# Four-block cross-attention stack: a new order of steps at the start of block 0, zero fills by memset, and moved steps in the memory and sign blocks

## Chip, cores and metric

One core of a Trainium2 chip runs the whole program in one launch. The metric is device time in microseconds (us) of that core. TensorE (PE) multiplies matrices, VectorE (DVE), ScalarE (ACT) and GpSimd (POOL) work on vectors, and SyncE (SP) only issues DMAs. POOL issues DMAs too, from a queue of its own.

## The reference

`x` is 4 batches of 256 tokens by 256 channels, the context 4 batches of 512 tokens by 256 channels. Four layers follow one another, each with an attention over the context and a feed-forward network:

```
x = x + tanh(g_xattn[i]) * xattn_i(layernorm(x), ctx, mask)
x = x + tanh(g_ffn[i])   * ffn_i(layernorm(x))            # i = 0..3
```

- `xattn_0`: 16 heads of 16 channels, masked softmax, with Wq, Wk, Wv, Wo and biases. `xattn_1` (the memory block): no weights, one head of 256 channels, the context is key and value: `softmax(x @ c.T / 16) @ c`. `xattn_2`: 16 heads, int8 fake quantisation of x, Wq, the output and Wp. `xattn_3`: 16 heads, rms-normalised queries and keys, two softmaxes (257 image keys and 255 text keys).
- `ffn_0`, `ffn_1`, `ffn_3`: a shared expert and routed experts (top 2 of 8, top 2 of 8, top 6 of 16). `ffn_2` (the sign block): `relu(x @ sign(Wup).T * s1) @ sign(Wdown).T * s2`.

## The kernel before

All matrices are fp32. `passes` (L652) makes one product of three: high by high, low by high and high by low parts, so most tensors have a `_hi` and a `_lo` twin: ACT rounds the high part out of PSUM or out of the raw load, DVE (or POOL) subtracts it for the low part.

Blocks 0, 2 and 3 go batch by batch through the same steps, named by short keys: `ln` (statistics of x), `xt`/`xe` (x turned on PE, evacuated), `kt`/`ke` (keys computed, evacuated), `kw` (keys written to a scratch tensor in memory by SP), `q`/`qe`/`qw` (the same of the queries), `kr`/`qr` (both read back by POOL into the score layout, in two phases), `v`/`ve` (values), `sc` (scores of one group of a head on PE), exp on ACT (`probs`, L1107 and L1109), `cl` (clip on DVE, L1516), and the product with the values (`values`, L961). In block 3 the keys are normalised on DVE (`kn`, L1343) and turned by PE (`tk`, `tq`, L864). In blocks 2 and 3 a first stretch of scores gives the row maxima (`nmx`, L1422 to L1425), which go through memory (`maxima_out`) and come back as a row of the query stack.

`order(blk)` sorts the steps by numbers: `r + early` from the tables PREP and FIRST_SHIFT, or a number in FIRST_PLACES. Each engine executes its steps in that order. `LEADS` lists steps of the next block that are done inside the feed-forward network before it, by tile; `HOOKS` does the same for closing adds ("add") and extra weight work ("extra"). A function in the table `between` runs behind the named step.

A query stack holds, for each head, only that head's 16 channels; the other partitions must be zero. Block 0's stacks are filled by memset at the start. For blocks 2 and 3 `clear_other_heads` copies zeros from memory with two 512 KB DMAs per stack, in three places: inside ffn 1 (`queries_cleared`), at the start of block 2 and of block 3 (`clear_second`). A score matmul waits for the reads (`d_r..`), the constants (`d_au..`) and the zeros.

In the memory block DVE does `statistics(b)` and `normalize(b)` (xn, L2400), POOL the root and `cn_lo` (L2377, one 128x1024 subtraction for batch 2 and one for batch 3).

## Time and profile before

| what | value |
|---|---|
| median of 3 runs | 1081.18 us (1081.12 to 1086.29) |
| profiled execution | 1080.25 us |
| its span, first to last instruction | 1078.4 us |
| mean granted TensorE clock | 0.968 of full |
| busy PE, DVE, ACT, POOL | 91%, 68%, 54%, 37% |

The sum of a change is made against the profiled execution, 1080.25 us; the median lies 0.93 us above it. A row of the timeline gives the start, the duration, engine, line and operation, how many instructions are merged (x), and in brackets how long the engine idled before and what ended the idling.

### The profile page before, as it was taken

How to read it: one execution, taken by the hardware profiler on the slowest of the kernel's cores; microseconds unless marked ns; L12 is line 12 of the kernel's file. 1: busy time of each engine (PE TensorE's matmuls, PEld its weight loads, DVE VectorE, ACT ScalarE, POOL GpSimd, SP SyncE). 2: the span in 40 equal slices, each digit the busy share in tenths (PEclk: the TensorE clock that was granted, in tenths of full speed). 3: DMA queues.
4: the chain of work that ended last, by engine and by line, in shares of the span. 5: the costliest groups of instructions: out<-in, count | busy, mean ns of one | idle time of the engine just before them, and what ended most of it. 6: DMA issues, size and time to landing. Idle time of an engine off the chain costs nothing.

```text
span 1078.4 us, 18023 instructions
## 1 busy us (share of the span) xinstructions
PE 978.7 (91%) x6408; PEld 745.1 (69%) x6408; DVE 729.5 (68%) x1635; ACT 583.4 (54%) x1129; POOL 402.4 (37%) x524
## 2 busy tenths in 40 slices
PE   3899879899989999879999887899999999999998
PEld 2656548787777878555664776566555588888887
DVE  6467775748888658768987776877676265545444
ACT  3688765444445544146668552355655645545553
POOL 5525414446414445413313234332210244444452
PEclk9899999999999999879999989799999899999999
DMA  6946805464532577955521639562511344555553
GB/s 180 258 94 146 192 19 162 141 190 144 140 128 55 152 149 196 204 90 111 142 49 52 137 108 173 112 142 57 123 36 48 87 127 128 168 145 176 160 154 106
DMA packets 82547, 139.68 MB, mean 130 GB/s; under 512 B 11661, under 2 KB 40614, under 8 KB 79642
## 3 DMA queue, kind: packets, MB, share of 16 engines
q1 hardware_dynamic: 71034, 101.93, 32.1%
q0 software_dynamic: 11424, 36.60, 20.0%
q8 instruction: 52, 0.85, 0.4%
q14 instruction: 37, 0.30, 0.1%
HBM read 116.56 MB, written 22.97 MB: 129 GB/s over the span
## 4 chain that ended last, share of the span: by engine, by line
PE 67%; DVE 15%; DMA 5%; ACT 5%; issue 4%; POOL 3%; SPq 1%; DVEq 0%; ACTq 0%; POOLq 0%
PE psum L652 42%; PE psum L961 8%; PE psum L921 6%; PE psum L935 5%; ACT probs L1107 2%; DVE nmx L1422 1%; DMA maxima_out<-nm_st 1%; DMA ff_raw<-in_ff 1%; PE psum L880 1%; DVE nmx L1423 1%; PE psum L759 1%; DMA weights_out<-combine 1%; DVE probs L1516 1%; POOL keys L1170 1%; DVE nmx L1425 1%
## 5 line engine op out<-in xcount | busy, mean ns | idle before, releaser
L1109 ACT ACTIVATE probs<-psum 128x512 f32<-128x512 f32 x256 | 144.5, 597 | 84.9 <-PE psum L921 81.6
L652 PE MATMUL psum<-ff_xh,ff_wh 128*128 128x512 f32 x424 | 171.3, 404 | 8.0 <-POOL ff_wl L2028 7.1
L921 PE MATMUL psum<-queries,keys 128*128 128x512 f32 x384 | 157.7, 441 | 16.6 <-ACT probs L1107 6.2
L652 PE MATMUL psum<-ff_xh,ff_wl 128*128 128x512 f32 x392 | 153.9, 393 | 0.0
L2028 POOL TENSOR_TENSOR ff_wl<-ff_raw,ff_wh 128x512 fp32r<-128x512 f32 x89 | 115.0, 1292 | 98.6 <-ACT ff_wh L1957 98.6
L652 PE MATMUL psum<-ff_wh,ff_hh 128*128 128x256 f32 x456 | 128.6, 286 | 7.3 <-DVE ff_hl L2092 7.2
L935 PE MATMUL psum<-keys,queries 128*128 128x512 f32 x256 | 115.7, 471 | 15.8 <-issue 6.3
L652 PE MATMUL psum<-ff_wh,ff_hl 128*128 128x256 f32 x456 | 128.1, 285 | 0.0
L2077 DVE TENSOR_TENSOR psum<-ff_s,psum 128x512 f32<-128x512 f32 x98 | 68.2, 695 | 82.1 <-PE psum L652 80.9
L961 PE MATMUL psum<-probs,values 128*32 128x256 f32 x1664 | 112.6, 394 | 3.4 <-DVE probs L1516 3.2
L2033 POOL TENSOR_TENSOR ff_wl<-ff_raw,ff_wh 128x256 fp32r<-128x256 f32 x89 | 67.1, 754 | 122.4 <-ACT ff_wh L1965 122.3
L921 PEld LDWEIGHTS psum<-queries,keys 128*128 128x128 f32 x384 | 71.1, 194 | 58.5 <-ACT probs L1109 20.4
L652 PE MATMUL psum<-ff_wl,ff_hh 128*128 128x256 f32 x392 | 111.1, 283 | 0.0
L2072 DVE TENSOR_TENSOR ff_s<-psum,ff_w 128x512 f32<-128x512 f32 x98 | 67.3, 687 | 45.9 <-DMA ff_w<-weights_out 15.5
L1957 ACT ACTIVATE ff_wh<-ff_raw 128x512 fp32r<-128x512 f32 x89 | 56.1, 630 | 77.8 <-PE psum L652 59.8
L652 PEld LDWEIGHTS psum<-ff_xh,ff_wh 128*128 128x128 f32 x424 | 80.5, 190 | 25.4 <-POOL ff_wl L2028 10.0
L652 PEld LDWEIGHTS psum<-ff_wh,ff_hh 128*128 128x128 f32 x456 | 87.6, 192 | 14.7 <-issue 9.8
L2092 DVE TENSOR_TENSOR ff_hl<-psum,ff_hh 128x512 fp32r<-128x512 f32 x98 | 67.5, 689 | 38.4 <-ACT ff_hh L1945 37.4
L935 PEld LDWEIGHTS psum<-keys,queries 128*128 128x128 f32 x256 | 50.4, 200 | 61.2 <-DVE nmx L1423 22.6
L1425 DVE TENSOR_REDUCE nmx<-psum 128x1 f32<-128x512 f32 x128 | 81.0, 684 | 17.3 <-PE psum L935 16.6
L1107 ACT ACTIVATE probs<-psum,aug 128x512 f32<-128x512 f32 x128 | 80.2, 693 | 20.5 <-PE psum L921 20.2
L652 PEld LDWEIGHTS psum<-ff_wh,ff_hl 128*128 128x128 f32 x456 | 87.8, 192 | 0.6
(276 smaller groups left out, 2164.8 us busy)
## 6 DMA issues: line engine op xcount, KB each, us to landing
ff_w<-weights_out SPq DMA_DIRECT2D x94, 256.0 KB
ff_raw<-in_ff SPq DMA_DIRECT2D x89, 256.0 KB, 4.0
ff_raw<-in_ff SPq DMA_DIRECT2D x102, 128.0 KB, 2.1
keys_out<-keys_turned SPq DMA_DIRECT2D x24, 512.0 KB, 3.7
keys<-keys_out POOLq DMA_DIRECT2D x48, 256.0 KB, 5.1
queries_out<-queries_turned SPq DMA_DIRECT2D x24, 256.0 KB, 3.2
keys<-keys_out POOLq DMA_DIRECT2D x48, 128.0 KB, 5.3
queries<-queries_out POOLq DMA_DIRECT2D x32, 192.0 KB, 5.8
```

What stands on the lines that cost most here:

```text
L652: last = eng.matmul(dst, lhs[i](k), rhs[j](k), start=start and n == 0, stop=stop and n == groups * len(pairs) - 1, skip_group_check=True)
L921: then(eng.matmul(dst, kst[buf(c)][:, pair, kt * P:(kt + 1) * P], qst[buf(c)][:, :, pair, :], start=True, stop=True, skip_group_check=True ...
L935: then(eng.matmul(bank(st), qst[buf(b)][:, m, pair, qt * P:(qt + 1) * P], kst[buf(b)][:, pair, :], start=True, stop=True), "mx_full")
L961: last = eng.matmul(psum[32 * j:32 * j + 32, SUM_BANK, col:col + S], values[:, c % 2, slot, h * VW:h * VW + 32], probs[:, n % 3, i, j, :], ...
L1107: ins = eng.activation(dst, src, ACT.Exp, scale=SCALE, bias=aug0[:, KT * c + kt:KT * c + kt + 1])
L1109: ins = eng.activation(dst, src, ACT.Exp, scale=SCALE)
L1425: ins = eng.tensor_reduce(at_(0), bank(st), AX.X, ALU.max, negate=True)
L2028: then(eng.tensor_tensor(wl_up(n, 0, 2 * D), raw(n)[:, 0:2 * D], wh(n, 0, 2 * D).bitcast(F32), ALU.subtract), "f_w1r")
L2033: then(eng.tensor_tensor(wl_down(n), raw(n)[:, BD:BD + D], wh(n, BD, BD + D).bitcast(F32), ALU.subtract), "f_w2r")
L2072: then(eng.tensor_tensor(ff_s[:, slot, :], psum[:, GATE_BANKS[slot], :], ff_w[s][:, :], ALU.mult), "f_sw")
L2077: then(eng.tensor_tensor(product(slot), ff_s[:, slot, :], product(slot), ALU.mult), "f_hm")
L2092: then(eng.tensor_tensor(ff_hl[:, slot, :], whole, ff_hh[:, slot, :].bitcast(F32), ALU.subtract), "f_hr")
```

## The change

It has four parts.

1. **Start.** PE runs 40 matmuls of 128x256 (`WARM_UP`) on constant rows before its first real work; their result is overwritten. DVE sets these rows ahead of its memset of a query stack. SP loads the first context and x ahead of the small constants. `FIRST_PLACES[0]` writes out the order of block 0's first steps: x of batch 0 is turned before the keys, batch 0's keys and queries are written and read back before batch 1's work, batch 0's values stand behind batch 1's queries, and batch 1's values inside the scores. SP waits, behind the write of batch 0's queries, until the reads of phase 0 have landed, and loads the contexts and x of batches 2 and 3 and Wo behind batch 1's writes.
2. **Memory block.** `cn_lo` goes in 8 pieces of 128x256; statistics and normalisation of batch 3 stand one tile earlier; the wait `c_xt` moves from statistics to normalize.
3. **Zeros.** `zero_queries` fills a whole stack by four POOL memsets of 128x1024, each waited for, in the same three places. The 1 MB of DMA per place and its semaphores go.
4. **Sign block and block 3.** The add of tiles 2 and 3 moves from tile 13 to 14, DVE's `kk` (kn) of batch 0 from tile 13 to 12, POOL's first read of the keys is led at tile 13, and the split of Wo (one CAST and one subtraction on POOL) moves out of the sign block to behind a step of block 3.

```diff
+WARM_UP = 40
...
-         7: [("turn", 1), ("halves", 1)], 8: [("extra", 0)], 9: [("add", 0, (0, 1))], 13: [("add", 0, (2, 3)), ("extra", 1)]},
+         7: [("turn", 1), ("halves", 1)], 8: [("extra", 0)], 9: [("add", 0, (0, 1))], 14: [("add", 0, (2, 3))]},
...
-         12: [("q", 0), ("tk", 0, 1), ("sq", 0, 2), ("ms", 0, 2), ("te", 0, 1), ("kw", 0)],
-         13: [("kk", 0, 2), ("tq", 0), ("qe", 0), ("qw", 0)], 14: [("ln", 1)]}}
+         12: [("q", 0), ("tk", 0, 1), ("sq", 0, 2), ("ms", 0, 2), ("te", 0, 1), ("kw", 0), ("kk", 0, 2)],
+         13: [("tq", 0), ("qe", 0), ("qw", 0), ("kr", 0, 0)], 14: [("ln", 1)]}}
...
+FIRST_PLACES = {0: {("ln", 0): -40, ("lm", 0): -39, ("xt", 0): -38.5, ("xe", 0): -38, ("kt", 0, 0): -37, ("kt", 0, 1): -36.9,
...
+        ("v", 1, 0): 16.2, ("ve", 1, 0): 17.2, ("v", 1, 1): 20.2, ("ve", 1, 1): 22.2},
...
-    def clear_other_heads(eng, i):
+    def zero_queries(eng, stack):
         for m in range(2):
-            r = 64 * (1 - m)
-            eng.dma_start(qst[i][r:r + 64, m, :, :].rearrange("p j c -> p (j c)"),
-                          a["zeros"].to_broadcast([64, NP * S])).then_inc(sems[f"d_zero{i}"], 16)
+            for pairs in (slice(0, JJ), slice(JJ, NP)):
+                then(eng.memset(stack[:, m, pairs, :].bitcast(F32), 0.0), "q_zeroed")
+                zeroed[0] += 1
+                eng.wait_ge(sems["q_zeroed"], zeroed[0])
...
-                then(eng.tensor_tensor(cn_lo[:, b % 2], cn_raw[:, b % 2], cn_hi[:, b % 2].bitcast(F32),
-                                       ALU.subtract), "c_cnl")
+                for kt in range(KT):
+                    ins = eng.tensor_tensor(cn_lo[:, b % 2, kt], cn_raw[:, b % 2, kt],
+                                            cn_hi[:, b % 2, kt].bitcast(F32), ALU.subtract)
+                then(ins, "c_cnl")
...
-                if i in (0, 2):
-                    statistics(i // 2 + 2)
-                elif i in (1, 3):
-                    normalize(i // 2 + 2)
+                if i in (1, 2):
+                    normalize(i + 1)
+                if i in (0, 1):
+                    statistics(i + 2)
...
-        heads(0, ff[0][5], {("qw", 0): rest, ("qw", 1): more, ("qw", 3): rows_of_queries}).main()
+        heads(0, ff[0][5], {("qw", 0): lambda: eng.wait_ge(sems["d_r10"], 16 * 8), ("qw", 1): lambda: (rest(), more()), ("qw", 3): rows_of_queries}).main()
...
-        heads0 = attend[0][1](eng, {("qe", 0): values_matrix, ("sc", 0, 3): others, ("sc", 0, 7): last,
+        heads0 = attend[0][1](eng, {("xe", 0): lambda: context(1), ("qe", 0): lambda: w_part(WV), ("xe", 1): biases,
+                                    ("sc", 0, 9): others, ("sc", 0, 13): last,
...
+        eng.wait_ge(sems["ones_done"], 4)
+        for _ in range(WARM_UP):
+            eng.matmul(psum[:, SCORE_BANKS[0][2], 0:2 * P], half_rows[:, 0, :], half_rows[:, :, :].rearrange("p h c -> p (h c)"),
+                       start=True, stop=True, skip_group_check=True)
```

SP's queue in block 0, before, from the write of batch 0's keys on (`ct_raw_123` and `ct_raw_124` are the contexts of batches 2 and 3, `w_raw` is Wo):

```order
L1570 DMA keys_out<-keys_turned 128x2x512 x2
L1570 DMA queries_out<-queries_turned 128x2x256 x2
L2536 DMA ct_raw_123<-in_ctx_t 128x2x512
L2536 DMA x<-in_x 128x2x256
L2536 DMA ct_raw_124<-in_ctx_t 128x2x512
L2536 DMA x<-in_x 128x2x256
L2536 DMA w_raw<-in_w 128x512
L1570 DMA keys_out<-keys_turned 128x2x512 x2
```

and in the changed kernel at the same place:

```order
L1578 DMA keys_out<-keys_turned 128x2x512 x2
L1578 DMA queries_out<-queries_turned 128x2x256 x2
L1578 DMA keys_out<-keys_turned 128x2x512 x2
L1578 DMA queries_out<-queries_turned 128x2x256 x2
L2546 DMA ct_raw_123<-in_ctx_t 128x2x512
L2546 DMA x<-in_x 128x2x256
L2546 DMA ct_raw_124<-in_ctx_t 128x2x512
```

The loads of batches 2 and 3 have moved behind both writes of batch 1.

ACT around the first exps of block 0, before (`probs` are the exps, `o_t` the first evacuated output):

```order
L1107 ACTIVATE probs<-psum,aug_152 128x512 x4
L2723 ACTIVATE ctx_hi<-ct_raw_123 128x2x512
L2723 ACTIVATE ctx_hi<-ct_raw_124 128x2x512
L2736 ACTIVATE g_all<-g_all 128x8
L1107 ACTIVATE probs<-psum,aug_152 128x512 x4
L2719 ACTIVATE w_hi<-w_raw 128x512
L1073 ACTIVATE values<-psum 128x2x16x16
L1107 ACTIVATE probs<-psum,aug_152 128x512 x5
L1120 ACTIVATE o_t<-psum 128x256
```

and after the change:

```order
L1115 ACTIVATE probs<-psum,aug_152 128x512 x10
L2734 ACTIVATE ctx_hi<-ct_raw_123 128x2x512
L2734 ACTIVATE ctx_hi<-ct_raw_124 128x2x512
L2745 ACTIVATE g_all<-g_all 128x8
L1115 ACTIVATE probs<-psum,aug_152 128x512 x3
L1128 ACTIVATE o_t<-psum 128x256
L1115 ACTIVATE probs<-psum,aug_152 128x512
L2730 ACTIVATE w_hi<-w_raw 128x512
L1115 ACTIVATE probs<-psum,aug_152 128x512 x3
L1081 ACTIVATE values<-psum 128x2x16x16
```

The high parts of contexts 2 and 3 stand behind ten exps instead of four, and values and Wo behind the first `o_t`. That `o_t` waits, in both kernels, for the low parts of contexts 2 and 3, which DVE makes behind its second clip before and behind its third after.

DVE at the end of the sign block, before (`ff_hh`, `ff_hl` are halves of the hidden layer, `o_n` and `x` the closing add, `kn` the normalised queries of block 3):

```order
L1360 TENSOR_TENSOR keys_turned<-psum,keys_turned 128x2x256
L2085 CAST ff_hh_101<-ff_s_95 128x512
L2092 TENSOR_TENSOR ff_hl_102<-ff_s_95,ff_hh_101 128x512
L2103 TENSOR_TENSOR o_n<-psum,down_row 128x256
L2104 SCALAR_TENSOR_TENSOR x<-o_n,scal,x 128x256
L2103 TENSOR_TENSOR o_n<-psum,down_row 128x256
L2104 SCALAR_TENSOR_TENSOR x<-o_n,scal,x 128x256
L1343 SCALAR_TENSOR_TENSOR kn<-psum,rms,rows 128x256 x2
```

and after:

```order
L1368 TENSOR_TENSOR keys_turned<-psum,keys_turned 128x2x256
L1351 SCALAR_TENSOR_TENSOR kn<-psum,rms,rows 128x256 x2
L2093 CAST ff_hh_101<-ff_s_95 128x512
L2100 TENSOR_TENSOR ff_hl_102<-ff_s_95,ff_hh_101 128x512
L1368 TENSOR_TENSOR queries_turned<-psum,queries_turned 128x2x256
```

`kn` has moved ahead of the halves and of the four adds.

## Rows read from the trace of the kernel before

**Rows 1.** The page: busy time and share of the span, by engine.

```profile
PE 978.7 (91%) x6408; PEld 745.1 (69%) x6408; DVE 729.5 (68%) x1635; ACT 583.4 (54%) x1129; POOL 402.4 (37%) x524
```

**Rows 2.** Timeline of PE at the start of block 0.

```profile
11.40 0.77 PE L652 MATMUL psum<-ctx_hi,w_hi 128*128 128x512 f32 x1 [11.40 <-DVE ctx_lo L2775]
...
16.32 0.60 PE L837 MATMUL psum<-ident_r,xn 128*128 128x128 f32 x4
...
23.48 0.80 PE L652 MATMUL psum<-ctx_hi,w_hi 128*128 128x512 f32 x1 [3.13 <-DVE ctx_lo L2782]
...
39.97 0.96 PE L921 MATMUL psum<-queries,keys 128*128 128x512 f32 x3 [1.43 <-DMA keys<-keys_out]
```

**Rows 3.** Stretches of the start: each engine's busy us, PEclk, DMA share, GB/s.

```profile
22.00:32.00 10.00, 7.78 (x25) 6.33 (x26) 8.64 (x21) 3.02 (x5) 3.68 (x7) 0.54 1.04 304
...
40.00:48.00 8.00, 6.20 (x39) 3.81 (x39) 1.96 (x2) 7.49 (x13) 0.00 (x0) 0.91 1.00 321
48.00:60.00 12.00, 10.97 (x90) 5.06 (x83) 7.96 (x10) 11.06 (x20) 10.19 (x16) 0.92 0.93 177
```

**Rows 4.** Timeline of SP's queue, same start.

```profile
18.01 0.91 SPq L1570 DMA_DIRECT2D keys_out<-keys_turned  x2
22.16 1.14 SPq L1570 DMA_DIRECT2D queries_out<-queries_turned  x2
...
34.58 0.88 SPq L1570 DMA_DIRECT2D keys_out<-keys_turned  x2
```

**Rows 5.** DMA issues of the first 50 us: KB each, median us to landing.

```profile
keys_out<-keys_turned SPq DMA_DIRECT2D x4, 512.0 KB, 8.8
```

**Rows 6.** Timeline of POOL, start.

```profile
4.34 3.51 POOL L663 MEMSET keys<- 128x4096 f32 x1
...
30.98 3.98 POOL L1170 DMA_DIRECT2D keys<-keys_out  x8
```

**Rows 7.** Timeline of ACT, first exps.

```profile
42.80 2.02 ACT L2723 ACTIVATE ctx_hi<-ct_raw 128x1024 fp32r<-128x1024 f32 x2
...
51.96 2.42 ACT L1107 ACTIVATE probs<-psum,aug 128x512 f32<-128x512 f32 x4
```

**Rows 8.** Timeline of DVE, start.

```profile
24.05 3.00 DVE L2790 TENSOR_TENSOR bias<-bias_raw,bias 1x1280 fp32r<-1x1280 f32 x2
...
48.41 2.35 DVE L2782 TENSOR_TENSOR ctx_lo<-ct_raw,ctx_hi 128x1024 fp32r<-128x1024 f32 x2
```

**Rows 9.** Timeline of DVE, memory block and end of the sign block.

```profile
315.11 2.74 DVE L2400 TENSOR_SCALAR xn<-x,mv,rstd 128x256 f32<-128x256 f32 x2
...
325.25 1.84 DVE L1668 TENSOR_SCALAR ve<-mv 128x4 f32<-128x4 f32 x1
...
634.14 0.69 DVE L1360 TENSOR_TENSOR keys_turned<-psum,keys_turned 128x512 fp32r<-128x512 f32 x1 [0.32 <-ACT keys_turned L1012]
...
638.86 0.88 DVE L1343 SCALAR_TENSOR_TENSOR kn<-psum,rms,rows 128x256 f32<-128x256 f32 x2
```

**Rows 10.** Timeline of POOL, memory block and start of block 2.

```profile
315.26 2.45 POOL L2377 TENSOR_TENSOR cn_lo<-cn_raw,cn_hi 128x1024 fp32r<-128x1024 f32 x1 [1.73 <-ACT cn_hi L2325]
...
449.67 4.00 POOL L1170 DMA_DIRECT2D queries<-queries_out  x8 [4.12 <-DMA queries_out<-queries_turned]
...
466.03 1.04 POOL L1170 DMA_DIRECT2D queries<-maxima_out  x2 [12.36 <-DMA maxima_out<-nm_st]
```

**Rows 11.** Timeline of PE, memory block and starts of blocks 2 and 3.

```profile
317.91 0.66 PE L2229 MATMUL psum<-ident_r,xn 128*128 128x128 f32 x4 [2.38 <-DVE xn L2400]
...
468.52 0.80 PE L921 MATMUL psum<-queries,keys 128*128 128x512 f32 x1 [4.92 <-DMA queries<-maxima_out]
...
639.79 1.12 PE L864 MATMUL psum<-ident_r,kn 128*128 128x128 f32 x4 [4.71 <-DVE kn L1343]
...
656.57 0.48 PE L935 MATMUL psum<-keys,queries 128*128 128x512 f32 x1 [3.66 <-issue]
```

**Rows 12.** A stretch of block 2's start: columns as in Rows 3.

```profile
456.00:460.00 4.00, 2.96 (x6) 1.38 (x6) 3.93 (x11) 0.00 (x0) 0.00 (x0) 0.52 1.47 134
```

More of the change, by code:

```diff
@@ L272, in order @@
             early_ = off + (FIRST_SHIFT[blk] if c == 1 else 0)
-            if c == 0:
-                early_ = FIRST_PLACES.get(blk, {}).get((name, arg), early_)
-            at(r + early_, name, c, *(() if arg is None else (arg,)))
+            step = (name, c) if arg is None else (name, c, arg)
+            at(FIRST_PLACES.get(blk, {}).get(step, r + early_), *step)
             if name == "sq":
@@ L621, in flamingo @@
              ("d_small d_ident d_bias d_w2 d_w2n d_rows0 d_rows2 d_rows3 d_rows3a d_gate d_mask1 d_down d_fu0 d_fu1 d_fu2 d_fd0 d_fd1 d_fd2 d_fw0 d_fw1 d_fw2 d_wm "
-              "d_cn0 d_cn1 d_out d_kw d_qw d_nw d_r00 d_r01 d_r10 d_r11 d_nr0 d_nr1 d_kept d_aq d_au0 d_au1 d_zero0 d_zero1").split())
+              "d_cn0 d_cn1 d_out d_kw d_qw d_nw d_r00 d_r01 d_r10 d_r11 d_nr0 d_nr1 d_kept d_aq d_au0 d_au1").split())
     START = ("v_init ct_l0 ones_done beta_used bp_used z_done g_tanh ct_h ct_l w0_h w0_l bias_h bias_l w2_l "
@@ L776, in wait_loaded @@
                 wait(eng, f"d_au{buf(b)}", constants(blk, buf(b)))
-                if blk:
-                    eng.wait_ge(sems[f"d_zero{buf(b)}"], 16 * 2 * (1 + (blk == 3 and b == 1)))
-                else:
-                    eng.wait_ge(sems["q_zeroed"], 2)
+                eng.wait_ge(sems["q_zeroed"], 2 + 4 * {0: 0, 2: 1 + b, 3: 2 + b}[blk])
                 eng.wait_ge(sems["s_zeroed"], 1)
@@ L1257, in clear_second @@
                 wait(eng, "f_acc", ACC_DONE[blk])
-                clear_other_heads(eng, buf(1))
+                zero_queries(eng, qst[buf(1)])
                 constant_rows(1)
@@ L2387, in statistics @@
         def statistics(b):
-            wait(eng, "c_xt", b)
             for qt in range(QT):
@@ L2398, in normalize @@
             wait(eng, "c_pout", b + 1)
+            wait(eng, "c_xt", b)
             for qt in range(QT):
@@ L2552, in _ @@
         load(w_raw[:, WK], a["w0"][:, WK], "d_w01")
+        load(ct_raw[0][:, :, :], a["ctx_t"][:, :, 0:M], "d_ct0")
+        load(x[:, 0:QT, :], x_rows[0], "d_x0")
         load(ident_raw[:, :], a["ident"], "d_ident")
@@ L2555, in _ @@
         load(bias_c[:, :], a["bias_cols"], "d_ident")
-        load(x[:, 0:QT, :], x_rows[0], "d_x0")
-        load(ct_raw[0][:, :, :], a["ctx_t"][:, :, 0:M], "d_ct0")
         load(w_raw[:, WQ], a["w0"][:, WQ], "d_w00")
@@ L2682, in start @@
             eng.wait_ge(sems["v_init"], 1)
-        heads0, heads2, heads3 = attend[0][2](eng, {("ln", 0): start}), attend[2][2](eng), attend[3][2](eng)
+        heads0, heads2 = attend[0][2](eng, {("ln", 0): start}), attend[2][2](eng)
         heads0.main()
@@ L2705, in queries_cleared @@
             eng.wait_ge(sems["c_pv"], T)
-            clear_other_heads(eng, FIRST_BUFFER[2])
+            zero_queries(eng, qst[FIRST_BUFFER[2]])
         ff[1][2](eng, None, heads2, queries_cleared)
@@ L2710, in _ @@
         weights3((WK, WKI, WV, WVI))
-        ff[2][2](eng, heads2, heads3, lambda i: weights3(((WQ,), (WO,))[i]))
+        heads3 = attend[3][2](eng, {("nr", 0, 1): lambda: weights3((WO,))})
+        ff[2][2](eng, heads2, heads3, lambda _: weights3((WQ,)))
         heads3.main()
@@ L2723, in context, with biases @@
             then(eng.activation(ctx_hi[:, :, b * M:(b + 1) * M], ct_raw[b][:, :, :], ACT.Copy), "ct_h")
-        def values_matrix():
-            context(1)
-            w_part(WV)
+        def biases():
             eng.wait_ge(sems["d_bias"], 80)
@@ L2763, in w_part @@
             then(eng.tensor_tensor(w_lo[:, m], w_raw[:, m], w_hi[:, m].bitcast(F32), ALU.subtract), "w0_l")
-        then(eng.memset(qst[0][:, :].bitcast(F32), 0.0), "s_zeroed")
         for half in range(2):
@@ L2768, in _ @@
                 then(eng.memset(half_rows[64 * r:64 * r + 64, half, :].bitcast(F32), float(r == half)), "ones_done")
+        then(eng.memset(qst[0][:, :].bitcast(F32), 0.0), "s_zeroed")
         eng.wait_ge(sems["d_ident"], 48)
@@ L2783, in context, with biases @@
                                    ALU.subtract), "ct_l")
-        def values_matrix():
-            context(1)
-            w_part(3, WV)
+        def biases():
             eng.wait_ge(sems["bias_h"], 1)
@@ L2791, in values_matrix @@
                                        ALU.subtract), "bias_l")
-            masks()
         def others():
@@ L2817, in masks @@
             eng.wait_ge(sems["aug_done"], 1)
-        between = {("lm", 0): queries_matrix, ("qe", 0): values_matrix, ("cl", 0, 1): others,
-                   ("cl", 0, 2): lambda: w_part(4, WO)}
+        between = {("lm", 0): queries_matrix, ("xe", 0): lambda: context(1), ("qe", 0): lambda: w_part(3, WV),
+                   ("xe", 1): biases, ("lm", 1): masks, ("cl", 0, 2): others,
+                   ("cl", 0, 3): lambda: w_part(4, WO)}
         eng.wait_ge(sems["d_x0"], 16)
@@ L2934 @@
         np.concatenate([v["L1_ffn_shared_down"], v["L1_ffn_w_down"].reshape(-1, D)], 0))
-    arrays["zeros"] = np.zeros((1, NP * S), np.float32)
     arrays["one"] = np.ones((1, HALF), np.float32)
```

2 lines of the change are left out of this document (removed), and 7 rows, old and new, of the table FIRST_PLACES.

## The prediction, made before the changed kernel ran

> **What bounds the kernel now.** I read the page first: PE is busy 91% of the span [rows 1], so a change pays only where PE, or the engine PE waits for, stands idle. The timelines then show where these gaps are. They sit at the borders of stages, and the change touches four of them.
>
> At the start of block 0 PE does its first matmul at 11.40 us and its first score at 39.97, having waited for the keys to come back from memory [rows 2]. In between it runs slowly: from 22 to 32 us the granted clock is 0.54, near the lower of its two levels (1.2 GHz) [rows 3]. The first 12 matmuls, of 512 columns, take from 11.40 to 16.32, 0.41 us each; a second gap of 3.13 us ends at 23.48 [rows 2]. SP writes batch 0's keys at 18.01 and queries at 22.16, batch 1's keys only at 34.58 [rows 4]. POOL asks for the keys at 30.98 [rows 6], 13 us after SP's write, because it first waits for the queries and for statistics of batch 1. From 48 to 60 us ACT (11.06 of 12 us) and PE (10.97) are both full [rows 3].
>
> In the memory block DVE's xn takes 2.74 us, for two instructions that take 0.7 elsewhere, while POOL's cn_lo of 2.45 us runs; PE waits 2.38 us for it [rows 9 to 11]. A little later `ve` takes 1.84 us, for four numbers per partition [rows 9]. At the start of block 2 PE waits 4.92 us for the row of maxima, which took 12.36 us of POOL's time to land, and the DMA engines move only 134 GB/s then, with a share of 1.47 [rows 10 to 12]. At the end of the sign block PE waits 4.71 us for `kn` on DVE and later 3.66 us for the loads of block 3 [rows 11].
>
> **The sum, part by part.**
>
> *Start, keys.* x of batch 0 is turned before the keys, and the queries follow the keys at once. If the warm-up gives full clock, the 12 key matmuls stand about 0.21 us apart instead of 0.41 (the upper level is twice the lower), which saves 12 x 0.2 = 2.4 us. So the keys are written at about 15.8 (18.01 - 2.2) and the queries at about 18.0 (22.16 - 2.2, less the gap in between). Written keys take up to 8.8 us to land [rows 5] at that load, less here since nothing else is underway: I take 5.5. POOL is free then, so it reads the keys from about 21.5 instead of 30.98. It needs 4 us for both phases' keys (3.98 for eight issues, [rows 6]) and 2 for the queries. The reads of phase 0 land 6 us after their issue, near 29.5. PE must by then have done batch 1's keys and queries and batch 0's values. These wait for the bias, 3.00 us on DVE [rows 8], which now stands behind xt_lo of batch 1: I place the first score between 31.5 and 34, 6 to 8 us earlier than 39.97.
>
> *Start, what is late next.* The contexts of batches 2 and 3 are now issued behind the landing of phase 0 and batch 1's writes: two keys writes of 512 KB and two queries writes of 256 KB. SP gets there at about 32, so context 3 goes out at about 33.3. With 4.4 MB underway from 30.5 on (2.75 of writes and contexts, 1.1 of phase 1 and 0.5 of constants) at the 304 to 321 GB/s of [rows 3] the last lands at 45; with a share for each queue it lands some 10 us after its issue, at 43.3. ACT has its ten exps done by 39 or 40 and then stands before ctx_hi of batch 3, until L, its landing. From L: ctx_hi 1.01 (half of 2.02) and the tanh 0.2, two exps 1.2 (2.42 for four), DVE's clip (as wide as two ctx_lo halves, so about 1.2) and its two ctx_lo 2.35 [rows 7, 8], then the first `o_t` 0.4: exp 14 starts at L + 6.4. With L = 43.3 that is 49.7, against 51.96 [rows 7]. But the batch 1 values and Wo's split, done before this point until now, are still open: two evacuations and a rounding, 1.9 us of ACT in a stretch that is full [rows 3]. That gives 51.6. Their matmuls run beside the exps, PE being no fuller than ACT there. **The start is worth 0**, though its first score comes 6 to 8 us sooner. Ends: L = 40 gives 3 us of gain, L = 48 a loss of 4.5.
>
> *Memory block.* A piece of cn_lo is a quarter of 2.45 us, 0.6, so DVE is held for a piece at most, and normalize(3) moves out of its way a tile earlier. From PE's path go 2.4 us at xn and about 1.2 at `ve`, as far as PE waits for its row sums (ends 0 and 1.7): about 3. Against it stand the first four fills in ffn 1: 128x4096 took 3.51 us [rows 6], so a piece of 128x1024 takes 0.88, and they meet DVE's small routing operations. I take off 1.5 (ends 0 and 3.5). **1.5 of gain**, between -0.5 and 3.5.
>
> *Does a fill hold DVE?* xn began at 315.11 and ended at 317.85, just behind POOL's cn_lo, 315.26 + 2.45 = 317.71 [rows 9, 10]: DVE stood until POOL was through. These rows show it for a subtraction on POOL that reads; for a fill, which only writes, I keep both ends. The Trainium skill, page "SBUF — State Buffer", section "Who interferes with whom", says that DVE's two-port operations (cast, copy, tensor_scalar) contend with GpSimd for a port pair that is locked for a whole instruction, and that a DVE operation with two SBUF inputs contends only with a GpSimd operation that reads. By that rule the casts and tensor_scalars meeting a fill wait up to its end and reductions do not; the sum would stay within my ends.
>
> *Block 2's start.* Two zero transfers of 512 KB go; POOL spends 3.5 us on fills instead of some 1 us on two issues, hidden in its wait of 4.12 us for the queries [rows 10]. The 1 MB stands for 7.5 us of transfer at 134 GB/s [rows 12]. The maxima, on which POOL waits until 466.03 [rows 10], would then be there at about 458.5 to 461, and PE's 4.92 us [rows 11] go, since PE's work before them ends at 468.52 - 4.92 = 463.6. **5 of gain**: 1 if the write is slowed by the query reads, not the zeros; 6.5 if the clock then also stays up.
>
> *Sign block and block 3.* `kn` of 0.88 us, now at 638.86 behind a CAST, a subtraction and four adds, can follow keys_turned, which ends at 634.14 + 0.69 = 634.8 [rows 9]. PE's tq comes at about 635.75, 4.0 us earlier than 639.79 [rows 11]. The halves then wait for `kn` by 0.9, hidden in what is left of the gap. The keys' reads are issued at tile 13 and not behind the root of batch 1, so the 3.66 us before PE's first maxima matmul [rows 11] go too, less some of the 3.5 us of fills, which here follow all of batch 0's reads. **7 of gain**, ends 4 (loads still late) and 8.5 (should the clock, which falls after such gaps as at 23 us, stay up).
>
> **Sum:** 0 - 1.5 - 5 - 7 = -13.5 us. 1080.25 - 13.5 = 1066.75 for the profiled execution, 1067.7 set against the median of 1081.18. A measurement of this kernel tells about 0.5%, 5.4 us, from no change: under 1075.8 counts as faster.
>
> **The rivals.**
>
> - *The context loads are the new wait.* As above, with L at 50 to 52 instead of 43.3: exp 14 at 57 to 58.5, a loss of 5 to 7 us with the late values. For it: SP's wait is new, the DMA share was 1.00 or more from 22 to 48 us [rows 3]. Against: about 2 MB of the load has by then gone. Total 1073 to 1075. Chance 0.17.
> - *The start's gain is kept.* Context 3 lands by 40 and the 6 to 8 us survive: total 1060 to 1063. Chance 0.10.
> - *The gains are given back downstream.* Block 3's maxima are reduced on DVE, and weight loads are issued by tiles. If PE only waits later for DVE or DMA, half of blocks 2 and 3 is lost: -13.5 + 6 to 9, total 1074 to 1077. Against: PE's gap at 468 ends with a transfer [rows 11], which no engine's load takes the place of. Chance 0.13, half of it on either side of 1075.8.
> - *The fills hold DVE.* Three places of 3.5 us, 10.5 in all, on top of the sum: total 1078, no change. Against: the maxima that DVE reduces in blocks 2 and 3 come from PSUM, and nothing that I read there was stretched. Named beside it: it is the strict reading of the port lock in the section cited above. Chance 0.05.
> - *Slower.* PE idles 3 to 6 us around exp 10, where ACT stands before context 3; the clock falls, as it did to 0.54 around the 3.13 us gap at 23 us [rows 2], and stays low through the full stretch that follows [rows 3]. At the lower level 12 us of full work become 24 less overlaps, about 8 to 10 lost per 12 us. It decides if it holds for some 25 us: 1067.7 + 19 = 1087. Against: with PE busy 6.20 of 8 us the clock was 0.91 again [rows 3]. Chance 0.05.
>
> **How the numbers follow.** My forecast, 1063 to 1073, has 0.50. With the kept start (0.10) and the late contexts (0.17) and half of the third rival, faster has 0.83; same 0.12, slower 0.05. The range of 8 in 10 takes in the forecast, the better start down to 1061 and the late contexts and part of the give-back up to 1076. The likeliest time is 1067.7.
>
> **What would show it.** In the changed trace: the first matmuls some 0.21 to 0.24 us apart; keys written near 15.8; first score at 31.5 to 34; an ACT gap before ctx_hi that ends at 41 to 46 and exp 14 at about 50; xn of the memory block below 1.4 us and no PE wait of 2.4 behind it; no PE wait above 1 us for the maxima in block 2; PE's wait for `kn` under 1 us and the first maxima matmul of block 3 without its 3.66 us. I am wrong if exp 14 starts after 55, if the row of maxima in block 2 still takes over 8 us, or if the maxima of block 3 start less than 4 us earlier relative to the end of the sign block.

## The result and the profile after

The changed kernel ran at a median of 1073.95 us against 1081.15 (10 runs each); the ratio is 0.9943, with an interval of 0.9921 to 0.9964, so 6.2 us are gained by the ratio (7.2 between the medians). The forecast was 13.5. The profiled execution took 1073.27 us, its span 1071.3; before they were 1080.25 and 1078.4.

PE is busy 4.2 us more than before, although the 40 extra matmuls alone are 7.0 (page, busy time by engine):

```profile
PE 982.9 (92%) x6448; PEld 749.4 (70%) x6448; DVE 724.9 (68%) x1635; ACT 584.0 (55%) x1129; POOL 410.0 (38%) x536
```

A net number hides where time went, so I set the start of each ACT instruction in the trace after against the start of the same instruction before. I call the difference the shift; minus means earlier. The last column is the first experiment below, the changed kernel with its start put back:

| at (us in the kernel before) | changed kernel | start put back |
|---|---|---|
| 60, scores of block 0 | +7.0 | -0.9 |
| 300, before the memory block | +6.8 | +0.5 |
| 335, after it | +3.7 | -2.5 |
| 400, in ffn 1 | +2.1 | -3.9 |
| 480, block 2 underway | -2.4 | -7.5 |
| 620, in the sign block | -2.5 | -7.5 |
| 660, maxima of block 3 | -8.8 | -13.5 |
| 700, behind them | -7.5 | -13.1 |
| 1070, end | -7.1 | -11.4 |

The stages behind the start gain 14 us. The start loses 7. Its first score comes at 34.47 instead of 39.97 and its first exp at 35.17 instead of 40.51, but then ACT stands still. ACT's timeline after (start, duration, idle before and what ended it):

```profile
35.17 5.31 ACT L1115 ACTIVATE probs<-psum,aug 128x512 f32<-128x512 f32 x9
...
48.88 1.06 ACT L2734 ACTIVATE ctx_hi<-ct_raw 128x1024 fp32r<-128x1024 f32 x1 [7.43 <-DMA ct_raw<-in_ctx_t]
51.29 1.06 ACT L2734 ACTIVATE ctx_hi<-ct_raw 128x1024 fp32r<-128x1024 f32 x1 [1.36 <-DMA ct_raw<-in_ctx_t]
...
57.22 0.38 ACT L1128 ACTIVATE o_t<-psum 128x256 f32<-128x256 f32 x1 [3.04 <-DVE ctx_lo L2792]
57.50 0.68 ACT L1115 ACTIVATE probs<-psum,aug 128x512 f32<-128x512 f32 x1
```

ACT waits 7.43 us for context 2 and 1.36 for context 3, then 3.04 us for DVE's low parts. Exp 14 starts at 57.50; before it was 51.96 [rows 7]. SP's queue shows why the contexts are late:

```profile
33.32 1.00 SPq L1578 DMA_DIRECT2D queries_out<-queries_turned  x2
34.36 0.56 SPq L2546 DMA_DIRECT2D ct_raw<-in_ctx_t  x1
34.96 3.56 SPq L2546 DMA_DIRECT2D x<-in_x  x1
38.56 3.65 SPq L2546 DMA_DIRECT2D ct_raw<-in_ctx_t  x1
```

SP reaches the loads at 34.36, and two issues that elsewhere take 0.6 us take 3.56 and 3.65. Context 3 is issued over 38.56 to 42.21. The DMA engines are crowded there, and slower than in [rows 3] (same columns):

```profile
10.00:22.00 12.00, 9.47 (x41) 7.52 (x42) 8.98 (x20) 4.28 (x7) 8.34 (x13) 0.86 0.26 85
...
32.00:40.00 8.00, 7.01 (x41) 4.38 (x40) 1.29 (x2) 5.93 (x11) 0.15 (x1) 0.90 1.33 158
40.00:48.00 8.00, 2.69 (x28) 1.09 (x20) 1.16 (x1) 1.17 (x2) 0.61 (x2) 0.96 1.09 316
48.00:60.00 12.00, 6.46 (x35) 4.79 (x36) 3.75 (x6) 6.72 (x12) 7.93 (x15) 0.60 1.13 273
```

From 32 to 40 us they move 158 GB/s at a share of 1.33, and from 40 to 48 PE works 2.69 of 8 us where it worked 6.20 before. The split by queue (packets, MB, share) shows what was moved. First POOL's queue, 32 to 40 us; then SP's and POOL's, 40 to 48:

```profile
q0 software_dynamic: 467, 1.25, 131.4%
```

```profile
q1 hardware_dynamic: 1576, 2.35, 92.5%
q0 software_dynamic: 104, 0.18, 16.2%
```

From 32 to 40 us POOL's queue (batch 0's reads and the key constants) moves 1.25 of 1.26 MB and SP's queue nothing, although batch 1's writes were issued at 32.40 and context 2 at 34.36. SP's transfers move once POOL's have run out, at about 40. Ahead of that, from 10 to 22 us, the DMA engines are busy 26%: the loads have moved from a crowded place into a worse one, with a quiet one in front.

The warm-up did not hold in this execution. PE's timeline after:

```profile
1.79 7.04 PE L2845 MATMUL psum<-half_rows 128*128 128x256 f32 x40 [1.79 <-DVE half_rows L2777]
11.49 0.63 PE L845 MATMUL psum<-ident_r,xn 128*128 128x128 f32 x4 [2.65 <-DVE xn L1322]
...
12.93 0.41 PE L662 MATMUL psum<-ctx_lo,w_hi 128*128 128x512 f32 x1
13.16 0.60 PE L662 MATMUL psum<-ctx_hi,w_lo 128*128 128x512 f32 x1
...
16.12 0.61 PE L662 MATMUL psum<-ctx_hi,w_hi 128*128 128x512 f32 x1
```

It ends at 8.83, PE idles 2.65 us before xn, and after a few matmuls at the upper level (0.41 us each) the key matmuls run at 0.60 to 0.63, the lower one, as before. xn itself is late, 10.61 instead of 9.39, so the first key matmul starts at 12.62 and not at 11.40. The small constants now stand behind the first context and x in SP's queue, and DVE waits for them ahead of the statistics that xn needs:

```profile
7.53 0.42 DVE L2780 CAST ident_r<-ident_raw 128x128 fp32r<-128x128 f32 x1 [1.41 <-DMA bias_c<-in_bias_cols]
```

The keys are written at 18.74, later than the 18.01 of [rows 4].

In the other stages the rows answer to [rows 9 to 11]. DVE's xn and POOL's pieces in the memory block:

```profile
318.70 0.73 DVE L2410 TENSOR_SCALAR xn<-x,mv,rstd 128x256 f32<-128x256 f32 x2
```

```profile
321.93 2.83 POOL L2386 TENSOR_TENSOR cn_lo<-cn_raw,cn_hi 128x256 fp32r<-128x256 f32 x4 [5.41 <-ACT cn_hi L2333]
```

xn is 0.73 us (2.74 before), and lies ahead of cn_lo altogether: this shows what the new order is worth, and not whether pieces of cn_lo would have held DVE less. POOL at the start of block 2:

```profile
445.91 4.00 POOL L680 MEMSET queries<- 128x1024 f32 x4
...
461.91 1.03 POOL L1178 DMA_DIRECT2D queries<-maxima_out  x2 [6.65 <-DMA maxima_out<-nm_st]
```

The maxima are 3.8 us on their way (issued 458.14, POOL resumes at 461.91) instead of 10.9, and PE's first score of block 2, at 466.81, waits for nothing. DVE, then PE, at the end of the sign block and the start of block 3:

```profile
632.24 0.87 DVE L1351 SCALAR_TENSOR_TENSOR kn<-psum,rms,rows 128x256 f32<-128x256 f32 x2
...
647.14 2.16 DVE L1322 TENSOR_SCALAR xn<-x,mv,rstd 128x256 f32<-128x256 f32 x2
```

```profile
633.16 0.66 PE L872 MATMUL psum<-ident_r,kn 128*128 128x128 f32 x4 [0.59 <-DVE kn L1351]
...
640.43 0.35 PE L662 MATMUL psum<-ff_wh,ff_hh 128*128 128x256 f32 x1 [2.81 <-DVE ff_hl L2100]
...
648.72 0.47 PE L943 MATMUL psum<-keys,queries 128*128 128x512 f32 x1 [0.49 <-issue]
...
683.14 0.50 PE L943 MATMUL psum<-keys,queries 128*128 128x512 f32 x1 [2.07 <-DMA queries<-queries_out]
```

PE's waits of 4.71 and 3.66 us are 0.59 and 0.49. Two new ones stand beside them: 2.81 us for `ff_hl`, which is now behind the adds of tiles 2 and 3, and 2.07 us (0.87 before) for the query reads at 683. And xn takes 2.16 us beside a fill of POOL.

### The profile page after: what moved, and what is told of

Its sections match the earlier page's. It is cut to its first block, busy times and chain, and to the rows that moved or that the text cites. A ratio compares the mean times of both kernels' runs of the same rounds, so it can differ in the third digit from the quotient of the medians.

```text
span 1071.3 us, 18119 instructions
## 1 busy us (share of the span) xinstructions
PE 982.9 (92%) x6448; PEld 749.4 (70%) x6448; DVE 724.9 (68%) x1635; ACT 584.0 (55%) x1129; POOL 410.0 (38%) x536
## 4 chain that ended last, share of the span: by engine, by line
PE 68%; DVE 14%; DMA 6%; ACT 4%; issue 3%; POOL 3%; SPq 1%; DVEq 0%; ACTq 0%; POOLq 0%
PE psum L662 43%; PE psum L969 8%; PE psum L929 6%; PE psum L943 5%; ACT probs L1115 1%; PE psum L888 1%; DMA queries<-queries_out 1%; DMA ct_raw<-in_ctx_t 1%; DVE nmx L1433 1%; DVE nmx L1430 1%; DVE nmx L1431 1%; DMA weights_out<-combine 1%; PE psum L770 1%; DVE probs L1524 1%; DMA keys<-keys_out 1%
## 5 line engine op out<-in xcount | busy, mean ns | idle before, releaser
L1965 ACT ACTIVATE ff_wh<-ff_raw 128x512 fp32r<-128x512 f32 x89 | 56.1, 630 | 75.2 <-PE psum L662 58.5
```

## The experiments

Two theories. **A:** the start loses because the loads of batches 2 and 3 lie in the crowded stretch, by their place in SP's queue, and all else gains as forecast. **B:** the new order of steps, the SP wait or the fills cost the time themselves. The number to compare is the shift of ACT against the kernel before at 60 to 120 us, where all traces are steady. Four traces have the same start (the changed kernel and the three experiments that undo a later part); they read +7.0, +7.7, +7.1 and +6.1 there, so a difference under about 1.6 us says nothing. Each run has one trace. Ratios are to the kernel before; that of the changed kernel is 0.9943.

**The start put back.** Everything of part 1 of the change is undone.

```diff
-FIRST_PLACES = {0: {("ln", 0): -40, ...
-        for _ in range(WARM_UP): ...
-  {("qw", 0): lambda: eng.wait_ge(sems["d_r10"], 16 * 8), ("qw", 1): lambda: (rest(), more()), ...
+  {("qw", 0): rest, ("qw", 1): more, ...
```

> The changed kernel with its whole start (part 1 of the change) put back as it was before; memory block, zeros, sign block and block 3 stay changed. If the start is what cost the 7 us (at exp 14 of block 0 the changed kernel stands 5.5 us behind the kernel before, at the end of block 0 about 7), this kernel runs at 1080.25 - 7 - 7.2 = about 1066 us, ratio 0.987, and its trace is level with the kernel before until 300 us. Rival: the stages behind gain only because they start late and other things lie better; then it stays near the changed kernel, 1073, ratio 0.994.

Measured: 0.9872 (0.9846 to 0.9898), 1066.23 us. Shift at 60 us: -0.9. The start is the loss. The rest gives 13.8 us by this ratio, about the forecast's 13.5; its parts did not come as forecast, and the match is in part luck (see below).

**The loads at their old place.** 

```diff
-  {("qw", 0): lambda: eng.wait_ge(sems["d_r10"], 16 * 8), ("qw", 1): lambda: (rest(), more()),
+  {("qw", 0): rest, ("qw", 1): more,
```

> The changed kernel, only SP's queue in block 0 as before: contexts and x of batches 2 and 3 and Wo are issued right behind batch 0's queries write, without the wait for the reads of phase 0; everything else of the new start stays. If the late landing of context 3 (ACT stood before its two roundings until 51.3) is the whole loss, exp 14 comes at 47 to 50 instead of 57.5 and the kernel gains 8 to 10 us, to 1064 to 1066, ratio 0.985. Rival: the loads then lie beside batch 0's reads and push the first score from 35 to 39 or later; exp 14 then comes at about 52 and the start is worth 0: 1067 to 1068.

Measured: 0.9921 (0.9894 to 0.9948). Shift +7.4: no gain that the shift shows, and exp 14 at 56.72, later than the rival had it too. ACT's timeline:

```profile
42.49 5.32 ACT L1115 ACTIVATE probs<-psum,aug 128x512 f32<-128x512 f32 x9 [8.16 <-PE psum L929]
...
49.57 1.99 ACT L2734 ACTIVATE ctx_hi<-ct_raw 128x1024 fp32r<-128x1024 f32 x2
...
56.44 0.39 ACT L1128 ACTIVATE o_t<-psum 128x256 f32<-128x256 f32 x1 [3.04 <-DVE ctx_lo L2792]
```

The contexts are there, but the wait now stands before the first exp, 8.16 us: PE's first score waits until 41.65 for the reads of batch 0, which in the changed kernel held up no score. Beside them now lie 1.75 MB of loads and 1 MB of batch 1's keys. So SP's wait can protect the reads, and theory A in the form "at the old place all is well" is wrong: in this order the old place is as bad as the new one.

**Without the wait for the reads.**

```diff
-  {("qw", 0): lambda: eng.wait_ge(sems["d_r10"], 16 * 8), ("qw", 1): lambda: (rest(), more()),
+  {("qw", 1): lambda: (rest(), more()),
```

> The changed kernel without SP's wait for the landed reads of phase 0; the loads stay behind batch 1's writes. SP's write of batch 1's keys went out at 32.40, and its data were ready on DVE at 25.2; without the wait it goes at about 25 and the context loads at about 31 (behind batch 1's queries, ready at 29.8), 3 to 4 us sooner than 34.4. If the wait is the cause, exp 14 comes 3 to 4 us sooner and the kernel gains as much, 1069 to 1070, ratio 0.990. If the queue of transfers is the cause (4 MB ahead of the contexts whatever the wait), the gain is under 1 us.

Measured: 0.9906 (0.988 to 0.9932). Shift +2.5, 4.5 less than with the wait. Batch 1's keys are written at 25.03 instead of 32.40, the contexts issued at 31.25 and 32.48, and ACT's second rounding starts at 46.77 instead of 51.29:

```profile
46.77 1.06 ACT L2734 ACTIVATE ctx_hi<-ct_raw 128x1024 fp32r<-128x1024 f32 x1 [0.90 <-DMA ct_raw<-in_ctx_t]
```

The first exp, at 34.20, is not later for it. With the loads behind batch 1's writes, the wait is 4.5 of the 7 us; the ratio's interval overlaps that of the changed kernel, so this rests on the traces.

**The loads ahead of batch 1's writes, behind the wait.**

```diff
-  {("qw", 0): lambda: eng.wait_ge(sems["d_r10"], 16 * 8), ("qw", 1): lambda: (rest(), more()),
+  {("qw", 0): lambda: (eng.wait_ge(sems["d_r10"], 16 * 8), rest()), ("qw", 1): more,
```

> The changed kernel with the loads of batches 2 and 3 behind the landed reads of phase 0, but ahead of batch 1's keys and queries writes instead of behind them. Contexts go out at about 32 with only phase 1's reads beside them, context 3 lands at 42 to 44, exp 14 comes at about 49 to 50, and the writes of batch 1 go out 4 us later, which nothing needs before batch 1's scores at about 70. Gain of 7 to 8 us on the changed kernel: 1066, ratio 0.987. Rival: batch 1's reads then land too late for its first scores and 2 to 4 us of it are given back at about 75.

Measured: 0.9894 (0.9868 to 0.992). Exp 14 comes at 52.61, not at 49 to 50. The shift is +2.1 at 60 us and still at 120, so batch 1's late writes, which take SP 4.35 and 3.81 us to issue, cost nothing at batch 1's scores, where the rival put the loss. At 165 it is +6.3. The 4.2 us come between 124 and 131 us of the kernel before. Most of it is a wait of PE for reads of keys that POOL issued at 118.47:

```profile
128.99 0.79 PE L929 MATMUL psum<-queries,keys 128*128 128x512 f32 x1 [2.65 <-DMA keys<-keys_out]
```

The changed kernel waits 1.30 us there and the run without SP's wait 2.73. The runs do not show that this loss has to do with the place of the loads.

**The loads in the idle stretch**, from 15 us on.

```diff
+        rest()
-        heads(0, ff[0][5], {("qw", 0): lambda: eng.wait_ge(...), ("qw", 1): lambda: (rest(), more()), ...
+        heads(0, ff[0][5], {("qw", 1): more, ...
```

> The changed kernel, new order of block 0 kept, but SP issues the contexts and x of batches 2 and 3 and Wo before the first keys write, at about 14 us, where the DMA engines of the changed kernel are busy 26% (10 to 22 us), and does not wait for the reads. 1.75 MB take about 7 us there. If the cause is only that the contexts lie in the crowded stretch, ACT has no gap before its roundings, exp 14 comes at 46 to 49 instead of 57.5 and the kernel reaches 1063 to 1066, ratio 0.985. Rival: the loads delay the writes of batch 0's keys and with them the first score, by more than 3 us; then 1068 or more.

Measured: 0.9877 (0.9855 to 0.9899). Shift +3.2. ACT waits for no context, but batch 0's keys, written at 19.24, land only at 27.5, and the first exp is at 39.02. The gap before the contexts went as expected, but the first exp is 3.9 us later than in the changed kernel, as the rival had it, and the time, 1068.03, is the rival's.

**The same place for the loads, with the old order.**

```diff
(as "the start put back", and)
+        rest()
-        heads(0, ff[0][5], {("qw", 0): rest, ("qw", 1): more, ...
+        heads(0, ff[0][5], {("qw", 1): more, ...
```

> The kernel with the start put back (ratio 0.9872), but the same loads at about 14 us as in the run before, instead of at 22.7. It tells the place of the loads from the order of the steps. If the old order gains nothing from it (its first score waits for POOL's read at 30.6, which waits for the queries and the statistics), it stays at 1066, 0.987, or gains 1 us because batch 0's reads have the DMA engines alone. If it gains as much as the new order does, the order is worth nothing.

Measured: 0.99 (0.9874 to 0.9926). Shift +2.1, so 3 us worse than the old order with the loads at 22.7. There the loads took a place that cost nothing; from 12.95 on they delay the landing of batch 0's queries, and POOL's first read comes at 30.81 instead of 27.92. With the loads at about this place the new order (+3.2) is no better than the old one (+2.1).

**The loads earlier still**, from 6.8 us on, before SP's wait for POOL's memset.

```diff
+        rest()
         eng.wait_ge(sems["z_done"], 1)
...
-  {("qw", 0): lambda: eng.wait_ge(...), ("qw", 1): lambda: (rest(), more()), ...
+  {("qw", 1): more, ...
```

> The changed kernel with the contexts and x of batches 2 and 3 and Wo loaded from about 6.5 us on, ahead of SP's wait for POOL's memset, and without the wait for the reads. They then lie fully ahead of batch 0's keys write, at 18.7. If the loss at the start is the crowding of transfers and nothing else, the first exp stays at 35, ACT stands before no context, and exp 14 comes at 47 to 48 (57.5 in the changed kernel; the roundings and the 3.0 us for which the first o_t waits for DVE's ctx_lo stay): 1064, ratio 0.984. Rival: the loads hold up context 1, x 1 and Wv, which batch 1's steps need from 12 us on, and the first exp slips to 38 or more: 1068.

Measured: 0.988 (0.9849 to 0.9911), median 1068.31; the profiled execution was the fastest of its runs (1062.46). Shift -1.6, 8.6 less than in the changed kernel, keys written at 17.96 and read at 22.50. The first exp did not slip:

```profile
34.12 5.32 ACT L1115 ACTIVATE probs<-psum,aug 128x512 f32<-128x512 f32 x9 [1.61 <-PE psum L929]
```

Exp 14 is at 48.91, where 47 to 48 was expected; the median missed the 1064 by 4 us. The loss at the start is gone once the loads lie ahead of all writes and SP waits for no read; the wait alone was 4.5 of it. Part of the 8.6 is luck: in this execution all twelve key matmuls ran at the upper level, in the changed kernel's four. And -1.6 is no better than the old start (-0.9, ratio 0.9872) by more than the spread: the early first score is worth nothing yet. Of theory B the wait for the reads holds; the order of steps costs nothing by itself that these runs show.

**And the roundings where ACT and DVE were idle.**

```diff
-  ("qe", 0): lambda: w_part(WV), ("xe", 1): biases, ("sc", 0, 9): others,
+  ("qe", 0): lambda: (w_part(WV), others()), ("xe", 1): biases,
...
-  ("lm", 1): masks, ("cl", 0, 2): others,
+  ("lm", 1): masks, ("qe", 1): others,
```

> As early_loads, and the roundings of contexts 2 and 3 go where ACT and DVE stood idle before the first exp: on ACT behind Wv's split (about 20 us), on DVE behind batch 1's queries (about 30 us), instead of behind exp 10 and clip 3. The 3.0 us before the first o_t and the 2.1 us of roundings leave the exps: exp 14 at 43 to 45, the start is worth 5 us or more against the kernel before: 1061, ratio 0.981. Rival: context 3 has not landed at 20 us and ACT's wait for it holds batch 1's keys, then nothing is gained on early_loads.

Measured: 0.9817 (0.9789 to 0.9845), 1060.82 us: 1.8% faster than the kernel before, 1.3% better than the change as made. Shift -4.7, although 11 of the 12 key matmuls ran at the lower level here. ACT's timeline shows the roundings in the gap ahead of batch 1's keys, and 13 exps, o_t and exp 14 with a gap of 0.28 us only:

```profile
21.38 2.00 ACT L2734 ACTIVATE ctx_hi<-ct_raw 128x1024 fp32r<-128x1024 f32 x2
...
36.78 5.31 ACT L1115 ACTIVATE probs<-psum,aug 128x512 f32<-128x512 f32 x9
42.38 2.43 ACT L1115 ACTIVATE probs<-psum,aug 128x512 f32<-128x512 f32 x4 [0.28 <-PE psum L929]
44.68 0.40 ACT L1128 ACTIVATE o_t<-psum 128x256 f32<-128x256 f32 x1
45.08 0.69 ACT L1115 ACTIVATE probs<-psum,aug 128x512 f32<-128x512 f32 x1
```

No run has the roundings moved in the old order, so how much of this needs the new order is open.

**Zeros by DMA.** `zero_queries` is `clear_other_heads` again, in all three places.

```diff
-                then(eng.memset(stack[:, m, pairs, :].bitcast(F32), 0.0), "q_zeroed")
+            eng.dma_start(qst[i][r:r + 64, m, :, :]..., a["zeros"].to_broadcast([64, NP * S])).then_inc(sems[f"d_zero{i}"], 16)
```

> The changed kernel with the zeros copied by DMA again, in all three places. If the two zero transfers held up the maxima in block 2, POOL's wait for maxima_out is back at 12 us (6.65 in the changed kernel), PE's wait before block 2's first score at 4.9, and the kernel loses 4.5 to 5.5 us: 1078.5, ratio 0.998. Rival: the fills' 12 us on POOL cost something too (xn in block 3 took 2.16 instead of 0.73 us, PE at the start of block 2 lost 1 us); then the loss is only 3.

Measured: 0.997 (0.9946 to 0.9994). POOL and PE in block 2:

```profile
469.44 1.04 POOL L1180 DMA_DIRECT2D queries<-maxima_out  x2 [12.33 <-DMA maxima_out<-nm_st]
```

```profile
471.89 0.50 PE L931 MATMUL psum<-queries,keys 128*128 128x512 f32 x1 [1.87 <-DMA queries<-maxima_out]
```

POOL's wait of 12.33 us is back, as expected. From SP's write of the maxima to POOL's start on them it takes 8.2 us here and 10.9 before, and 2.7 to 6.5 in the twelve traces with fills: that the zeros hold up the maxima is shown. PE's wait is 1.87 us here, not 4.9. Over this stretch (430 to 480 us) ACT gains 1.7 us against before where the changed kernel gains 4.6, so the fills are worth about 3 there; but the twelve traces with fills gain from 1.6 to 4.9, so this size is rough. And one step I had not named appears: from 365 to 400 us, in ffn 1, this kernel gains 0.0 us, the changed one 1.6 and each of the others with fills 1.5 to 1.8. All of it is one wait of PE for the low part of a weight. Before:

```profile
394.77 0.50 PE L652 MATMUL psum<-ff_xh,ff_wh 128*128 128x512 f32 x1 [1.50 <-POOL ff_wl L2028]
```

With the zeros by DMA it is 1.46 us, and in none of the twelve traces with fills is it there. The load of that weight lands 7.7 us after its issue in the two traces with zero transfers and 5.5 to 6.2 in the twelve.

**Part 4 undone.** 

```diff
-  9: [("add", 0, (0, 1))], 14: [("add", 0, (2, 3))]},
+  9: [("add", 0, (0, 1))], 13: [("add", 0, (2, 3)), ("extra", 1)]},
-  ... ("kw", 0), ("kk", 0, 2)], 13: [("tq", 0), ("qe", 0), ("qw", 0), ("kr", 0, 0)],
+  ... ("kw", 0)], 13: [("kk", 0, 2), ("tq", 0), ("qe", 0), ("qw", 0)],
... (and POOL's split of Wo back in the sign block)
```

> The changed kernel with part 4 undone: the tables of the sign block and the lead of block 3, and Wo's split on POOL back in the sign block. The changed trace stands 2.5 us ahead of before up to the end of the sign block and 7.5 behind it. If that is part 4's, the loss is 5 us: 1078.5, ratio 0.999, and PE waits 4.7 us for kn. Rival: a part of the 5 us is the zeros' (no 1 MB at block 3's start), then the loss is 3 to 4.

Measured: 0.9979 (0.9959 to 0.9999), 3.9 us more than the changed kernel by the ratios. From 620 to 700 us this kernel gains 2.2 us on before, the changed one 5.0. PE:

```profile
639.78 0.65 PE L872 MATMUL psum<-ident_r,kn 128*128 128x128 f32 x4 [4.58 <-DVE kn L1351]
```

The wait of 4.6 us for `kn` is back; part 4 is worth 2.8 us by the traces. The other 2.2 stay without part 4. They are not shown to be the fills' either: the run with zeros by DMA, which keeps part 4, gains 5.4 us over the same stretch.

**Memory block as before.**

```diff
-                if i in (1, 2):
-                    normalize(i + 1)
-                if i in (0, 1):
-                    statistics(i + 2)
+                if i in (0, 2):
+                    statistics(i // 2 + 2)
+                elif i in (1, 3):
+                    normalize(i // 2 + 2)
(and cn_lo in one piece of 128x1024 per batch)
```

> The changed kernel with the memory block as before (cn_lo whole, statistics and normalisation of batch 3 at their old tiles). The changed trace gains 3.0 us from 300 to 335; all of it should go: ratio 0.997, and xn takes 2.7 us again beside cn_lo. The chance of seeing 3 us in the ratio is small, the trace decides. Rival: under 1 us, if the gain came from the clock or from the start's shift.

Measured: 0.9972 (0.9946 to 0.9997). From 300 to 335 us its shift goes from +7.9 to +8.0; the changed kernel's from +6.8 to +3.7. PE:

```profile
325.85 0.66 PE L2237 MATMUL psum<-ident_r,xn 128*128 128x128 f32 x4 [2.38 <-DVE xn L2408]
```

The wait is the 2.38 us of before to the last digit: 3.1 us for this part. The pieces and the new order were undone together; the changed trace, where xn is past before cn_lo starts, says that the order is what counts.

**No warm-up.**

```diff
-        for _ in range(WARM_UP):
-            eng.matmul(psum[:, SCORE_BANKS[0][2], 0:2 * P], half_rows[:, 0, :], ..., start=True, stop=True, ...)
```

> The changed kernel without the 40 matmuls ahead of PE's work. In the changed trace the 12 key matmuls of batch 0 run from 12.6 to 16 or 17 us and the keys are written at 18.74, later than before the change (18.01), since xn came at 10.6 instead of 9.4. If the warm-up helps, the key matmuls take 0.41 us each without it, the keys are written 1 to 2 us later and the start loses as much; since context 3 sets exp 14, the end of the kernel moves by less than 1.5 us: ratio 0.994 to 0.996. Rival: nothing moves, 0.994.

Measured: 0.9939 (0.9916 to 0.9962), the changed kernel's ratio. Shift +8.9 against +7.0, little beyond the spread of 1.6, and not seen in the ratio. PE's key matmuls start at 13.70 and are at the upper level from the sixth on:

```profile
15.12 0.63 PE L662 MATMUL psum<-ctx_hi,w_hi 128*128 128x512 f32 x1
...
15.91 0.39 PE L662 MATMUL psum<-ctx_hi,w_lo 128*128 128x512 f32 x1
```

In the changed kernel's trace eight of the twelve ran at the lower level, here five. But the traces with the same warm-up differ among themselves. Across the ten of them the number is 0 to 11; in the early-loads run PE idled 2.85 us behind the warm-up and the key matmuls ran like this one, all at the upper level:

```profile
13.97 0.40 PE L662 MATMUL psum<-ctx_hi,w_lo 128*128 128x512 f32 x1
```

So one trace without the warm-up does not tell what it is worth; the ratio shows nothing.

## Why the prediction was wrong

**The start: this step failed.** The prediction said "the start is worth 0", from L, the landing of context 3, at 43.3, and gave the late contexts as a rival with 0.17. L was 51.3. The chain behind L was right: exp 14 at L + 6.4 was forecast, 57.50 - 51.29 = 6.2 came. L itself was 8 us off, in three terms. First, SP was to reach the loads at about 32 and did so at 34.36, because the reads of phase 0, on which it waits, were to land at 29.5 and did so at 32.4; the keys were written at 18.7 and not at 15.8, and read by POOL at 23.2. Second, the loads' issue was taken as 0.6 us each; that of x, which stands before context 3, took 3.56, so context 3 went out at 38.56 and not at 33.3. Third, it landed 12.7 us later, not 10. The rate was taken as 304 to 321 GB/s, from stretches in which SP's queue moved most of the bytes (2.78 of 3.04 MB from 22 to 32 us in the kernel before). The stretch between them is missing in [rows 3]:

```profile
32.00:40.00 8.00, 6.53 (x48) 5.79 (x46) 2.76 (x5) 3.21 (x6) 4.92 (x11) 0.94 1.20 236
```

There, with POOL's reads underway, the kernel before moved 236 GB/s. At this rate the 4.4 MB that the prediction counts from 30.5 on last until 49 (an estimate), not 45, and the rival would have looked likelier. The changed kernel moved 158 GB/s from 32 to 40, and nothing of it was SP's. The start cost 7.0 us by the shift, and 7.9 against the run with the old start. The rival with the late contexts is what came: exp 14 at 57.50 (57 to 58.5) and a total of 1073.95 (1073 to 1075), at a price slightly above its 5 to 7.

**The keys at 15.8: wrong.** The 2.4 us assumed that all key matmuls run at the upper level and that they start at 11.40 as before. They started at 12.62, behind the turn of x and an xn that was 1.2 us late, and eight of them ran at the lower level. The first score, at 34.47, lies half a us outside the 31.5 to 34. One reading was loose without harm: the 8.8 us of [rows 5] are a median, not the most.

**Memory block: right in kind, low in size.** 1.5 us were forecast, with 1.5 taken off for fills in ffn 1; 3.1 came, and the fills cost nothing there that the shift shows: DVE's routing operations kept their durations beside them, and a `ve` took 0.34 us instead of 0.17. That a piece of cn_lo holds DVE for a piece at most was not put to the test.

**Block 2: right.** 5 forecast, 4.6 by the shift. The 1 MB of zeros held up the maxima, as forecast: about 3 us of it by the run with DMA, the rest is not assigned.

**Sign block and block 3: right in kind, too high.** 7 forecast, 5.0 came; 6.3 had been gained by 660 us and 1.3 were given back to the query reads at 683, where PE waits 2.07 us instead of 0.87. The wait for `ff_hl` of 2.81 us, which the moved adds cause, was not in the sum.

**Does a fill hold DVE?** xn at 647.14 took 2.16 us where 0.73 is usual, beside a fill of 1 us per piece; reductions beside fills kept their 0.6. That agrees with the rule of the Trainium skill that the prediction cites ("SBUF — State Buffer", "Who interferes with whom"): a tensor_scalar can be held, a reduction not. The rival's 3.5 us per place did not appear: DVE lost 1.4 us here, and the 5.0 us of block 3 are what is left after it.

**Sum.** +7.0 - 3.1 - 1.6 - 4.6 - 5.0 = -7.3; the trace ends at -7.1, the profiled execution is 7.0 shorter. The three forecast gains are 12.7 us, not 13.5; that the whole behind the start is 14.3 and so near the forecast is luck, since 1.6 of it come from a step in ffn 1 that the prediction did not have, and the memory block's surplus covers block 3's lack. The start takes half of it.

## What to carry to other kernels

- A transfer that is moved out of the way of another goes into a place of its own: read the DMA share and the GB/s of the *new* place, with the traffic that the change itself brings there, and look for a stretch where the share is low. Here the DMA engines were busy only 26% of the time from 10 to 22 us; loads issued from 6.7 us on, ahead of all writes, no wait for the reads, and two roundings in idle time were worth 13 us against the change as made. Issued from 15 us on, just ahead of the keys' write, the same loads delayed the keys.
- Split a rate by queue before you use it. 304 GB/s was measured where SP's queue moved 2.78 of 3.04 MB; beside POOL's reads SP's queue moved nothing for 8 us.
- What stands next in an engine's order decides what an early first result is worth. The first exp came 5.3 us sooner and the fourteenth 5.5 us later.
- Judge an edit of a few us by the shift of the same instruction in two traces, stage by stage. The ratio of 10 runs knows 2.3 us either way here. But take the spread from traces that share the stage: four with one start lay within 1.6 us, and one trace of a warm-up told the opposite of another.
